# Normalising gathered token tiles on ScalarE instead of VectorE in a gated cross-attention and mixture-of-experts kernel

**Trace summary.** One profiled execution on the slowest core, in us unless ns is written; L12 is line 12 of the kernel. 1 busy time (PEld: TensorE's weight loads), 2 busy tenths in 40 slices (PEclk: granted clock), 3 DMA queues, 4 the chain that ended last, 5 costly groups with the idle time before them and its releaser, 6 DMA issues.

```text
span 148.6 us, 4195 instructions
## 1 busy us (share of the span) xinstructions
PE 132.3 (89%) x1211; PEld 112.8 (76%) x1211; DVE 96.4 (65%) x532; ACT 77.9 (52%) x174; POOL 121.3 (82%) x198
## 2 busy tenths in 40 slices
PE   6989999989988976976899999999999999899690
PEld 2748777756755733854899899999999999899680
DVE  1698999997479999988659644455454345453230
ACT  0548597594584387328055274654555555454210
POOL 6538985887968988898998998998998998997354
PEclk9999999999999999999689999999999999999997
DMA  3999999911101151115413454551111100111000
GB/s 107 237 281 265 368 350 293 278 52 39 41 18 36 41 121 45 36 38 131 111 36 96 115 125 117 140 144 53 41 36 55 35 27 34 39 36 53 16 5 0
DMA packets 20080, 15.20 MB, mean 102 GB/s; under 512 B 6606, under 2 KB 16978, under 8 KB 20058
## 3 DMA queue, kind: packets, MB, share of 16 engines
q1 hardware_dynamic: 17328, 10.59, 27.2%
q0 software_dynamic: 2272, 4.27, 8.5%
q10 hardware_dynamic: 458, 0.08, 0.3%
HBM read 10.12 MB, written 5.26 MB: 103 GB/s over the span
## 4 chain that ended last, share of the span: by engine, by line
PE 53%; DVE 8%; issue 5%; POOL 1%; ACT 0%; DVEq 0%; POOLq 0%
PE banks_o L1309 24%; PE banks_v L1300 13%; PE bank_q L1300 5%; PE bank_p L1300 5%; PE bank_x L1292 3%; DVE rows L708 2%; PE bank_x L1172 1%; DVE stats L721 1%; POOL out_dram L448 1%; DVE tokn L926 1%; DVE rows L724 0%; DVE rows L775 0%; ACT hT L556 0%; DVE rank_max L742 0%; DVE tok L937 0%
## 5 line engine op out<-in xcount | busy, mean ns | idle before, releaser
L1309 PE MATMUL banks_o<-w_sb,hT 128*128 x312 | 42.6, 281 | 3.3 <-issue 1.8
L1309 PEld LDWEIGHTS banks_o<-w_sb,hT 128*128 128x128 f32 x312 | 38.5, 194 | 4.5 <-issue 4.4
L425 POOL DMA_INDIRECT scratch<-rows,row_at x32 | 31.8, 994 | 8.6 <-issue 4.5
L937 DVE SCALAR_TENSOR_TENSOR tok<-banks_o,tok 128x128 f32<-128x128 f32 x39 | 13.7, 350 | 35.3 <-PE banks_o L1309 22.5
L499 ACT COPY w_now<-w_sb 128x512 f32 x39 | 23.6, 611 | 10.3 <-issue 10.3
L442 POOL MEMSET unused<- 128x400 f32 x53 | 24.4, 461 | 0.0
L448 POOL DMA_INDIRECT out_dram<-tok x21 | 20.8, 991 | 3.5 <-issue 3.3
L448 POOL DMA_INDIRECT out_dram<-tok,token_at x18 | 17.7, 984 | 6.8 <-DVE tok L937 4.0
L1300 PE MATMUL banks_v<-toknT,w_now 128*128 128x128 f32 x160 | 22.0, 282 | 0.0
L556 ACT ACTIVATE hT<-banks_v 128x512 f32<-128x512 f32 x20 | 11.9, 596 | 17.5 <-PE banks_v L1300 10.7
L1300 PEld LDWEIGHTS banks_v<-toknT,w_now 128*128 128x128 f32 x160 | 20.3, 199 | 0.0
(11 more groups left out here) (176 smaller groups left out, 245.7 us busy)
## 6 DMA issues: line engine op xcount, KB each, us to landing
tok<-scratch SPq DMA_DIRECT2D x39, 66.0 KB, 2.2
x_all<-in_x_dram SPq DMA_DIRECT2D x8, 256.0 KB, 4.4
w_sb<-in_L_ffn_W_dram SPq DMA_DIRECT2D x1, 2048.0 KB, 10.5
ctx<-in_ctx_dram SPq DMA_DIRECT2D x8, 128.0 KB, 4.3
scratch<-pad_rows SPq DMA_DIRECT2D x1, 528.0 KB
scratch<-rows,row_at POOLq DMA_INDIRECT x32
out_dram<-tok POOLq DMA_INDIRECT x21
out_dram<-tok,token_at POOLq DMA_INDIRECT x18
```

The source lines that it names most:

```text
L425: nc.gpsimd.indirect_dma_start(out=scratch, out_offset=bass.IndirectOffsetOnAxis(ap=row_at[:, g * GT + t:g * GT + t + 1], axis=0), in_=row ...
L937: nc.vector.scalar_tensor_tensor(out=tok[j][:, 0:D], in0=y_ps[j % 2], scalar=tok[j][:, SCALE:TOKEN], in1=tok[j][:, 0:D], op0=ALU.mult, op1 ...
L1309: last = nc.tensor.matmul(y_ps[j % 2], hT[j % DEEP][:, c * P:(c + 1) * P], w2_sb[:, bass.ds(w_at[j] + c * D, D)], start=(c == 0), stop=(c ...
```

**Starting point.**

| What | Value |
|---|---|
| Time, median of 3 runs | 146.72 us (146.46 to 148.03) |
| Span of the profiled execution, first to last instruction | 148.6 us |
| Mean granted TensorE clock in it | 0.982 of 2.4 GHz |
| TensorE busy | 132.3 us (89%) |
| VectorE busy | 96.4 us (65%) |
| ScalarE busy | 77.9 us (52%) |
| GpSimd busy | 121.3 us (82%) |

**Task.**

```python
x = x + tanh(g_xattn) * attention(layernorm(x), ctx, ctx, Wq, bq, Wk, bk, Wv, bv)   # within each batch entry of 64
h = layernorm(x)
route = sigmoid(h @ Wr + br)                       # 8 experts
e = argmax(route); p = max(route)
x = x + tanh(g_ffn) * p * (gelu(h @ W1[e]) @ W2[e])   # W1[e]: 128x512, W2[e]: 512x128
```

**Modification.** The scalar columns of a row are now SHIFT, RSTD, SCALE and TOKEN. VectorE makes SHIFT = -mean * RSTD for a group's 4 tokens per partition with one more instruction behind `scale_logits` (8 in all). `normalise_tile` leaves VectorE's program at all its places and becomes an Identity activation on ScalarE, with RSTD as scale and SHIFT as shift, each read per partition. On ScalarE tile 0 stands ahead of the function table's load, tile 1 behind it, tile 2 ahead of gelu(0), and tile j+3 behind gelu(j) and, where there is one, behind the tanh that follows it. The waits of the instruction are the same.

```diff
-MEAN, RSTD, SCALE, TOKEN, ROW = 128, 129, 130, 131, 132
+SHIFT, RSTD, SCALE, TOKEN, ROW = 128, 129, 130, 131, 132
...
+            def normalise_tile(j):
+                if j < FFN_TILES:
+                    act.wait_ge(tok_in[j], 16)
+                    after(act, toknT_done, j - 2)
+                    nc.scalar.activation(tokn[j % 2][:], tok[j][:, 0:D], ACT.Identity, bias=tok[j][:, SHIFT:RSTD],
+                                         scale=tok[j][:, RSTD:SCALE]).then_inc(tokn_ready, 1)
...
+            normalise_tile(0)
             nc.scalar.activation(gelu_table[:], tanh_gates[:], ACT.Gelu)
+            normalise_tile(1)
             copy_w1(2)
             copy_w1(3)
+            normalise_tile(2)
             for j in range(FFN_TILES):
                 gelu(j)
                 if j == 1:
                     tanh_logits(NG - 2)
                 if j == 3:
                     tanh_logits(NG - 1)
+                normalise_tile(j + 3)
                 if j + DEEP < FFN_TILES:
                     copy_w1(j + DEEP)
...
+                nc.vector.scalar_tensor_tensor(out=column(g, SHIFT), in0=column(g, SHIFT), scalar=-1.0,
+                                               in1=column(g, RSTD), op0=ALU.mult, op1=ALU.mult)
...
-            def normalise_tile(j):
-                if j < FFN_TILES:
-                    dve.wait_ge(tok_in[j], 16)
-                    after(dve, toknT_done, j - 2)
-                    nc.vector.tensor_scalar(tokn[j % 2][:], tok[j][:, 0:D], tok[j][:, MEAN:RSTD], tok[j][:, RSTD:SCALE],
-                                            ALU.subtract, ALU.mult).then_inc(tokn_ready, 1)
...
                     choose(NG - 1, 1)
-                    normalise_tile(5)
                     choose(NG - 1, 2)
                     move_rows(2)
                 for n in range(j + lead(j), j + 1 + lead(j + 1)):
                     copy_transposed(n + 1)
-                    if j > 0:
-                        normalise_tile(n + 2)
```

More of the change, by code:

```diff
@@ L723, in bn_aggr2 @@
             def bn_aggr2(g, t):
-                return nc.vector.bn_aggr(rows[:, g * GT + t, E + MEAN:E + SCALE], stats2[:, t, :])
+                return nc.vector.bn_aggr(rows[:, g * GT + t, E + SHIFT:E + SCALE], stats2[:, t, :])
             def choose(c, step):
@@ L1069, in _ @@
                     take_tiles(0)
-            normalise_tile(0)
             sums(NG - 1)
@@ L1076, in _ @@
             residual(NG - 1, 1)
-            normalise_tile(1)
             choose(NG - 3, 0)
@@ L1084, in _ @@
             choose(NG - 3, 3)
-            normalise_tile(2)
             choose(NG - 3, 4)
@@ L1096, in _ @@
             aggregate2(NG - 1, 1)
-            normalise_tile(3)
             aggregate2(NG - 1, 2)
@@ L1108, in _ @@
             sum_tiles(1)
-            normalise_tile(4)
             pass_experts(1)
```

**After the run.** The edit saved 0.71% of the run time.

| | before | after |
|---|---|---|
| Time, median | 147.44 us (146.46 to 148.54, 14 runs) | 146.44 us (145.97 to 146.84, 14 runs) |
| Ratio after to before | | 0.9929, interval 0.9902 to 0.9957 |
| Span of the profiled execution | 148.6 us | 144.4 us (its time was 146.31 us) |
| Mean granted TensorE clock in it | 0.982 | 0.988 |
| VectorE, ScalarE busy | 96.4, 77.9 us | 84.5, 92.7 us |

The gain is 1.0 us where 0.9 was forecast. In every run of this study the time is 1.7 to 2.3 us above the span, mostly 1.9. So the profiled execution of before, with a span of 148.6, took about 150.5 us: it was slower than all 14 runs of it, and a span is not to be set beside a median.

A forecast was written before the change was run, and what follows sets the result against it. TensorE was taken to bound the expert phase, with its stops at the join of the phases. Gains of 0.3 and 0.6 us there, nothing elsewhere, gave 146.72 - 0.9 = 145.8 us; range 144.0 to 147.2.

The forecast's parts named there:

- the join: Where the two phases meet, 56 to 75 us: TensorE's stops there shrink, gaining 0.3 and 0.6 us.
- Steady phase, "nothing here reaches the end": Expert phase: ScalarE still waits for TensorE with 0.4 us more queue per tile, so no gain or loss.
- Tile 5's load "too (65.6)": At the join: the load of tile 5 is issued 0.3 us earlier, at 65.6 us.
- The new wait on ScalarE: ScalarE stands at tile 5 from about 66.8 until its load lands at 67.8; group 7's tanh slips to 69.25.
- VectorE "less 0.5 for tiles 5 and 6": VectorE's chain behind group 7's route maximum shortens from 3.70 to 3.20 us, so it is free at 72.65.
- Tile 7: Its transpose at the join comes at 73.3 us against 74.3 before at full clock; 0.9 taken as gain.
- Those runs lack something: Median 146.72 lies 1.9 us under the 148.6 span; the clock's 1.7 us is the natural candidate.
- Rival 1: Before's median includes the lowered TensorE clock at the join; gain 0.9 + 1.7 = 2.6 us, time 144.1; chance 0.2.
- Rival 2: GpSimd's queue of stores ends the kernel, so nothing of the 0.9 us shows; time 146.8; chance 0.18.
- Rival 3: ScalarE blocked at tile 5's load: gain used up at a landing at 68.8, 148.4 us at 70.5; chance 0.09.
- Rival 4: ScalarE's normalisation so slow that it bounds the steady phase: 0.1 us excess makes 3.9, time 150; chance 0.03.
- What would show it: Profile signs of right, such as group 7's tanh near 69.3, and of wrong, such as last stores at 1.28 us spacing.

The follow-up runs named there:

- before freed: The kernel before the change with 12 of the 31 memsets in GpSimd's queue of stores left out: 147.95 us, ratio 1.0004.
- after freed: The changed kernel with 12 of the 31 memsets in GpSimd's queue of stores left out: 145.07 us, ratio to before 0.9776.
- The doubled work: After freed, with ScalarE normalising tiles 8 to 38 a second time into a spare buffer nothing reads: 145.26 us, ratio 0.9875.
- before freed with more fillers: Before freed, with 8 filler matmuls instead of 4 ahead of the transpose of tile 5: 146.21 us, ratio 0.9933.

**Why the prediction was right in total and wrong in place.**

The agreement of 0.9 and 1.0 is luck. The forecast made 0.9 at the join and nothing elsewhere; the runs show nothing at the join, gains ahead of it and behind it that the forecast had at a small cost and at nothing, a part from the clock, and a queue that hides the most of the sum.

The changed kernel's end is the later of two: TensorE's path and GpSimd's queue. With the queue freed the difference is 2.9 us (147.95 to 145.07), of which 1.0 shows. In the profiles of before freed and after freed, from the first transpose of probabilities to T38, it is 121.99 - 119.24 = 2.75 us:

| Stretch | gain |
|---|---|
| to T0: the new rows 0.35, tile 0 on ScalarE 0.25 | 0.60 |
| T0 to T7: the clock, which fell at 71 us in before freed and not in after freed | 1.53 |
| T0 to T7: the rest, at full clock (18.20 to 18.44) | -0.24 |
| T7 to T38: the steady steps | 0.86 |

Without the clock that is 1.2 us, which fits the 1.0 to 1.3 of the runs at the higher clock. And the 0.25 of tile 0 and the -0.24 behind it cancel: at the join proper the change wins nothing at full clock. The 1.0 us that shows is itself a matter of the clock: after took about the same at any clock (145.97 to 146.84 us at 0.982 to 0.995), since it ends at the queue, while before has 146.67 at 0.99 or more and 147.92 at 0.988 or less (59 runs). Set against after's 146.44, that is 0.2 us in the one and 1.5 in the other; the forecast counted its 0.9 at full clock.

Point by point, by the steps of the prediction:

- *Steady phase, "nothing here reaches the end"*: wrong, and the first of the steps that failed. I asked whether ScalarE or a late tile would hold TensorE's matmuls, and neither does; I did not ask what stands behind the wait of the transpose in TensorE's program. It is the load of offsets, whose delay shows at four steps, 0.86 us in all.
- *ScalarE's slack*: right. The doubled work changes nothing.
- *The price of the normalisation*: 0.45 taken, 0.483 measured; the next instruction starts 0.40 behind it (68.45 to 68.85), as taken. The Trainium skill's estimate (ScalarE: Activation LUTs, What ACT_TABLE_LOAD costs) of 0.48 us with two operands agrees. Its advice to keep multiply and add on VectorE (Rules for kernel authors) holds for the instruction, 0.34 against 0.48 us, and not for this kernel: with the 31 steady tiles on ScalarE T7 to T38 is 0.86 us shorter.
- *The shifts*: 0.1 each taken; 0.16 long, and the next instruction starts 0.08 behind. But group 5's logits, forecast 0.2 to 0.3 us later, came 0.28 earlier against the first transpose of probabilities (39.41 us behind it in before freed, 39.13 in after): the 0.35 us of the new rows, with its cause open, outweighs them.
- *Tile 0 and the table load*: 0.6 later forecast. Set against SyncE's issue of the first load (51.84 before, 50.55 after) the table load began 3.64 and 4.09 us behind: 0.45. And T0, forecast where it was, came 0.25 earlier, which the forecast lacks.
- *Tile 3*: right. T0 to T3 is 4.92 before and 4.55 in after freed, 0.37 less (0.3 forecast).
- *Tile 5's load "too (65.6)"*: right. It is issued 14.04 us behind the first load in before and 13.79 in after freed: 0.25 earlier, where 0.3 was forecast. (Set against T0, which moved by the same 0.25, it is 9.66 in both.)
- *The new wait on ScalarE*: the mechanism was right, the landing mis-sized. I took 2.2 us; ScalarE went on 2.68 us behind the issue in after freed and 3.27 in after. This puts the tanh 17.87 us behind the first load's issue in after freed instead of the forecast 69.25 - 51.84 = 17.41.
- *VectorE "less 0.5 for tiles 5 and 6"*: wrong. From the route maximum to the last step of the table it takes 3.70 us in before, 3.83 in after and 3.73 in after freed. Two operations (L757 and L873) take 0.68 and 0.69 us in after, where the same two took 0.57 and 0.38 in before, and the saving is not there. Why they are longer stays open.
- *Tile 7*: from the first load's issue to T7 was to be 73.3 - 51.84 = 21.46 us; it is 22.57 in after freed. The old join at full clock takes 22.53 in the kernel with only the steady tiles on ScalarE and 22.57 in before freed with more fillers, so my 74.3 - 51.84 = 22.46 for before at full clock was right, and the join's gain of 0.9 was nothing: the second step that failed. The misses of the last two points, 0.5 for the landing and 0.5 for VectorE's chain, make up the 1.1 us. T5 came 0.9 earlier, and T5 to T7 became 0.9 longer. Where the clock falls at 71 us the join's T7 does gain: 59.38 us behind the first transpose of probabilities with only the join on ScalarE, 60.32 in before freed.
- *"Those runs lack something"*: wrong. I set a span against times; as a time the profiled execution has 150.5, 3.8 above that median. Of the 59 runs of before 42 had the lower clock, so most runs do not lack it.
- *Rival 1* (clock in the median): largely true on TensorE's path; it had 0.2. Its 144.1 is not reached because of rival 2.
- *Rival 2* (GpSimd's queue): true for the changed kernel, whose freed form is 1.4 us faster and which has the narrow spread of such an end. Its condition, that before ends there too, fits only the 17 runs of before at 0.99 or more: 146.67, against 146.44 now.
- *Rival 3* (ScalarE blocked): true as a mechanism. At a landing of 2.7 us, with VectorE's chain not shortened, it uses up the join's gain, as the rival said of a landing at 3.2; the kernel is not slower, since the steady phase and the 0.35 us ahead of T0 remain.
- *Rival 4*: false.
- *"What would show it"*: the signs of right came (no stop ahead of tile 3, tile 5 released by ScalarE, the wait for its load, the late tanh, the steady step), but the tanh at 69.85 instead of 69.3; and so did two signs of wrong: the last stores 1.29 us apart without a wait for VectorE, and tile 7's transpose not before 74.3 (74.65, with the clock's fall at 56 us ahead of it).

What stays open: what decides on the clock's fall; what makes the new rows 0.35 us quicker ahead of T0; why after freed spreads over 2.8 us from run to run (143.19 to 145.99), of which only one run has a profile (the start of the attention phase alone differs by 0.9 us among the profiles, and the clock may add the 1.5); the 3.68 us gap of before's profile; and how much tile 5's place is worth in time, since its kernel and after freed were timed in different groups.

**What to carry to other kernels.**

On an in-order engine ask of each wait not only who waits but what is queued behind the waiting instruction, and how long that takes: here a transpose that was not late seems to have held back a register load that was, and 0.3 us less in the wait gave back up to 0.3 us at each load. For the same reason an instruction that waits for a DMA belongs behind those whose results another engine needs: tile 5 behind the tanh made T5 to T7 0.9 us shorter. And before a gain on one path is believed, look at the next queue: free it in both kernels, and the difference shows what the change is worth, if both ran at the same clock. Last, set profiles against an instruction that lies ahead of everything the change touches: measured from T0 the join looked like a loss of 0.3 us, because T0 itself had moved.

**What the runs showed that was not expected.**

- From the release of the transpose to the down matmuls behind a load of offsets it takes 2.13, 2.25 and 2.14 us in three kernels (rows above). That the load starts only at the release is inferred from these spacings; the trace has no row of the load itself. ScalarE's weight copy that stands behind a load of the same six offsets has 1.06 us of idle time ahead of it (111.25 above).
- Loads of one tile by the same queue land 1.7 to 3.5 us behind their issue in the changed kernel, where before had 1.9 to 2.6.
- The clock's fall, 3.4 us at 1.2 instead of 2.4 GHz, comes at one of two places, 56 us (after) or 71 us (before), or not at all, and before's two groups of runs are 1.25 us apart, less than the 1.5 that the fall costs between T0 and T7: in the faster group GpSimd's queue, which the path's gain can't pass, is likely the end.
